# Queries placed per head, the end of one expert layer reordered, and a longer lead in the other

## The chip, the core and the metric

The kernel runs on one core of a Trainium2 chip. The metric is the device time of one execution in microseconds. Before the change it is 1217.89 us, the median of three runs (1216.88 to 1222.16).

## What is computed

Four layers on x, 4 x 256 rows of 256 features (1024 tokens in 8 tiles of 128), in float32:

```python
# layer 0, attention: per token, 16 heads of x against 16 heads of ctx; residual
# layer 0, ffn: rmsnorm, causal attention (16 heads of 128), o_w; then 16 experts of 176, top 4,
#               plus a shared expert of 352; silu(g) * u, then down; residual
# layer 1, attention (this is what `attend` computes):
kv = (cond @ Wkv + bkv).reshape(1, -1, 2, H, hd)          # H = 16 heads of hd = 16
q = _fq_sym(q * scale, axis=-1); k = _fq_sym(k, axis=-1); v = _fq_sym(v, axis=2)
attn = softmax(einsum('bhqd,bhkd->bhqk', q, k)); attn = _fq_unsigned(attn, axis=-1)
out = einsum('bhqk,bhkd->bhqd', attn, v) @ Wp + bp         # all 1024 tokens against all 1024
# layer 1, ffn: 32 experts of 96, top 8 kept up to a share of 0.8, silu(g) * u, then down; residual
```

_fq_sym rounds to 127 steps on either side of zero, _fq_unsigned to 255 steps. Layernorms stand between the layers.

## The kernel before

**An expert layer** (`Experts`, `Route`). All experts' rows are laid one behind another and cut into chunks of 128 rows: 25 chunks in the first layer (`routed_layer`), 24 in the second (`threshold_layer`). Every token goes through every chunk, and a routing row multiplies the result by the token's weight for that expert. A step is one chunk for one half of the tokens (A or B_, 512 each): `gate_up` (12 matmuls: six for the gate, six for up), later `down` (six more). float32 is split into a high and a low part, so a chunk has to be loaded by SP into one of two raw buffers (`load`), split by ScalarE (`split_hi`) and GpSimd (`split_lo`) into a slot; `gate_up` waits for `w_lo` of its chunk. 8 slots are shared and the second layer has 3 more. The order of steps is made in `Experts.__init__` (L1253): with LEAD = 5 the first five steps are half A of chunks 0 to 4, then A and B_ alternate, B_ five chunks behind. `late_tails(hold)` says after which step which `down` comes. All engines walk the same steps, each in its own order of instructions (`on_scalar`, `on_tensor`, `on_vector`, and `if i == ...` for the rest); the order is written out by hand, and the engines meet at semaphores.

**Routing** (`Route`). For each half: `logits` on TensorE into `ps_x`, `take_logits`, `turn_logits`, `subtract_top` (VectorE, reads `ps_x`), `exponential` (ScalarE, loads the exponential's table), `probabilities`, `keep` and `weigh` (VectorE), `turn_weights` (TensorE), `take_rows` (ScalarE), `store` (SP, to DRAM, and SP waits until it has landed), and then `load_rows` per step, two DMAs on SP that spread one or two experts' rows over the partitions into one of four row slots. SP's queue holds the loads of weight chunks, this store and these row loads, in program order.

**The end of the first expert layer** also makes the second attention's operands (`KeysValues`): the last half's sums are turned back (`turn_tiles`), added, normed (`ask_root`, `root_on_scalar`, `scale_and_shift`, `norm_on_*`), turned (`turn_back`), split (`hi`, `lo`), projected to queries (`project_q`), rounded (`quantise_q`) and turned by pairs of heads (`turn_queries`). Before the change `turn_queries` uses two banks of half a bank's width in turn: TensorE turns four blocks, ScalarE (even pairs) or VectorE (odd pairs) copies them out, eight rounds per half.

**The attention** (`attend`). 8 tiles of 128 queries x 16 heads = 128 steps. Step i: TensorE `scores` (two matmuls of 128 x 512) into one of three buffers, VectorE's maximum, GpSimd's `shift`, ScalarE's exponential (128 x 1024), SP's DMA transpose, and six steps later `weigh` on TensorE. GpSimd also places the next tile's query of the same head (`place_q`), one per step. TensorE waits once per tile, at head 0, for the whole next tile:

```python
                    if h == 0:                                   # L2172
                        if t == 0:
                            pe.wait_ge(q_first, 1)
                        else:
                            pe.wait_ge(q_ready, t)
```

## Time and profile before

| | us |
|---|---|
| median of three runs | 1217.89 |
| the profiled execution | 1217.83 |
| its span, first to last instruction | 1216.0 |
| TensorE busy with matmuls, mean granted clock | 1042.7 (86%), 0.941 |
| VectorE, ScalarE, GpSimd busy | 770.1, 607.2, 347.9 |
| first expert layer | about 485 to 772 |
| attention of layer 1 | about 772 to 968 |
| second expert layer | about 969 to 1216 |
| a group of six gate, up or down matmuls at full clock | 1.40 |

A profile row gives start, duration, engine, line (L2180 is line 2180 of the kernel), operation and tiles; in brackets stands how long the engine was idle before it and what ended that. SPq is SP's DMA queue. The granted clock is a share of TensorE's full speed: 1.00 is 2.4 GHz, 0.50 is 1.2 GHz, and a mean between them is a stretch that had both.

### The profile page before, as it was taken

How to read it: one execution, taken by the hardware profiler on the slowest of the kernel's cores; microseconds unless marked ns; L12 is line 12 of the kernel's file. 1: busy time of each engine (PE TensorE's matmuls, PEld its weight loads, DVE VectorE, ACT ScalarE, POOL GpSimd, SP SyncE). 2: the span in 40 equal slices, each digit the busy share in tenths (PEclk: the TensorE clock that was granted, in tenths of full speed). 3: DMA queues.
4: the chain of work that ended last, by engine and by line, in shares of the span. 5: the costliest groups of instructions: out<-in, count | busy, mean ns of one | idle time of the engine just before them, and what ended most of it. 6: DMA issues, size and time to landing. Idle time of an engine off the chain costs nothing. (4 is left out here: it accounts for less than half of the span.)

```text
span 1216.0 us, 17172 instructions
## 1 busy us (share of the span) xinstructions
PE 1042.7 (86%) x5964; PEld 828.2 (68%) x5964; DVE 770.1 (63%) x1326; ACT 607.2 (50%) x1214; POOL 347.9 (29%) x501
## 2 busy tenths in 40 slices
PE   3999459999999998699999996677777777999997
PEld 1787348888888887477777875344545555788886
DVE  4699956565665655655664456788888665544444
ACT  4222046555565553644345443688888654333332
POOL 0122124322343222223312211366675131112110
PEclk9999769999999999799999997799898888999999
DMA  3000010010100000333333210399988822333321
GB/s 123 14 9 1 1 63 16 21 35 34 34 20 15 34 9 2 104 106 97 97 112 100 86 37 1 80 182 175 190 178 170 162 72 88 122 117 101 113 81 54
DMA packets 163107, 92.83 MB, mean 76 GB/s; under 512 B 140000, under 2 KB 141664, under 8 KB 162784
## 3 DMA queue, kind: packets, MB, share of 16 engines
q1 hardware_dynamic: 163040, 91.97, 29.2%
q8 instruction: 38, 0.62, 0.2%
q14 instruction: 29, 0.24, 0.1%
HBM read 57.07 MB, written 1.31 MB: 48 GB/s over the span
## 5 line engine op out<-in xcount | busy, mean ns | idle before, releaser
L2244 DVE TENSOR_REDUCE qa_top<-qa_s 128x1 f32<-128x1024 f32 x128 | 151.9, 1219 | 27.1 <-PE qa_s L2180 26.3
L2269 ACT ACTIVATE qa_e<-qa_s,qa_shift,kv_sq 128x1024 int16<-128x1024 f32 x128 | 153.1, 1204 | 26.6 <-POOL qa_shift L2148 25.9
L1328 POOL TENSOR_TENSOR moe_slot<-moe_raw,moe_slot 128x768 fp32r<-128x768 f32 x41 | 76.3, 1862 | 267.8 <-ACT moe_slot L1317 267.8
L2180 PE MATMUL qa_s<-kv_k_parts,hid 128*128 128x512 bf16 x256 | 83.0, 410 | 39.8 <-ACT qa_e L2269 21.3
L856 PE MATMUL ca_proj<-fT,ca_w 128*128 128x512 f32 x384 | 99.6, 407 | 3.2 <-DVE ca_w L966 3.2
L1358 PE MATMUL rb_moe_acc<-rb_moe_a,moe_slot 128*128 128x512 f32 x300 | 79.3, 401 | 8.9 <-DVE rb_moe_a L1404 8.7
L1377 DVE TENSOR_TENSOR tb_moe_m<-tb_moe_ps_u,tb_moe_gated 128x512 f32<-128x512 f32 x48 | 33.2, 691 | 80.8 <-PE tb_moe_ps_u L1339 73.6
L770 POOL TENSOR_TENSOR ca_e<-ca_e,ca_inv 128x128 f32<-128x128 f32 x64 | 25.6, 401 | 204.2 <-DVE ca_inv L1021 204.1
L1377 DVE TENSOR_TENSOR rb_moe_m<-rb_moe_ps_u,rb_moe_gated 128x512 f32<-128x512 f32 x50 | 34.5, 690 | 77.0 <-PE rb_moe_ps_u L1339 46.0
L856 PEld LDWEIGHTS ca_proj<-fT,ca_w 128*128 128x128 f32 x384 | 70.7, 192 | 18.1 <-DVE ca_w L966 3.6
L1339 PE MATMUL rb_moe_ps_g<-fT,moe_slot 128*128 128x512 f32 x300 | 79.8, 401 | 0.0
L1339 PE MATMUL rb_moe_ps_u<-fT,moe_slot 128*128 128x512 f32 x300 | 78.2, 396 | 1.2 <-DVE rb_moe_m L1377 1.2
L1398 ACT ACTIVATE tb_moe_a<-tb_moe_m 128x512 fp32r<-128x512 f32 x48 | 30.1, 632 | 94.1 <-PE tb_moe_acc L1358 74.2
L1398 ACT ACTIVATE rb_moe_a<-rb_moe_m 128x512 fp32r<-128x512 f32 x50 | 31.5, 631 | 89.8 <-DVE rb_moe_m L1388 81.1
L1358 PEld LDWEIGHTS rb_moe_acc<-rb_moe_a,moe_slot 128*128 128x128 f32 x300 | 56.3, 191 | 25.4 <-DVE rb_moe_a L1404 13.2
L2127 POOL TENSOR_SCALAR hid<-kv_q_parts,qa_side 128x128 bf16<-128x128 bf16 x112 | 68.0, 607 | 10.1
L1339 PEld LDWEIGHTS rb_moe_ps_u<-fT,moe_slot 128*128 128x128 f32 x300 | 56.3, 188 | 15.1 <-DVE rb_moe_m L1377 1.6
L1339 PEld LDWEIGHTS rb_moe_ps_g<-fT,moe_slot 128*128 128x128 f32 x300 | 55.7, 190 | 12.1 <-POOL moe_slot L1328 0.3
L902 PEld LDWEIGHTS ca_o<-ca_pT,ca_v 128*128 128x128 f32 x384 | 51.8, 189 | 13.3 <-DVE ca_oT L1005 6.2
L902 PE MATMUL ca_o<-ca_pT,ca_v 128*128 128x256 f32 (+1 forms) x384 | 53.8, 276 | 7.8 <-DVE ca_oT L1005 7.7
L881 PE MATMUL ca_s<-ca_k,ca_q 128*128 128x128 f32 (+1 forms) x384 | 59.1, 292 | 0.0
L443 PE MATMUL ha_psS<-ha_qk_prod,ident_sb 128*128 128x256 f32 x256 | 59.0, 390 | 0.0
(340 smaller groups left out, 2382.7 us busy)
## 6 DMA issues: line engine op xcount, KB each, us to landing
moe_raw<-in_rb_moe_w SPq DMA_DIRECT2D x25, 384.0 KB, 3.6
moe_raw<-in_tb_moe_w SPq DMA_DIRECT2D x24, 384.0 KB, 3.2
ca_raw<-in_ca_w SPq DMA_DIRECT2D x8, 768.0 KB, 4.3
tb_moe_rows<-tb_moe_routes SPq DMA_DIRECT2D x32, 192.0 KB, 2.9
rb_moe_rows<-rb_moe_routes SPq DMA_DIRECT2D x40, 128.0 KB, 3.0
tb_moe_rows<-tb_moe_routes SPq DMA_DIRECT2D x32, 128.0 KB, 3.0
ca_raw_o<-in_ca_wo SPq DMA_DIRECT2D x8, 256.0 KB, 2.6
tb_moe_rows<-tb_moe_routes SPq DMA_DIRECT2D x32, 64.0 KB, 2.7
```

The costliest lines, as they stand in the source:

```text
L856: ins = nc.tensor.matmul(b[:], w[x][:, m, ch, h * DH:(h + 1) * DH], c.fT[y][:, ch, half * HALF:(half + 1) * HALF], start=(n + ch == 0), st ...
L881: ins = nc.tensor.matmul(ps_s[k][:, c0:c0 + n_keys], qh[x][:, h, q0:q0 + P], kh[y][:, h, b * S:b * S + n_keys], start=False, stop=(tile == ...
L902: ins = nc.tensor.matmul(ps_o[:, h, q0:q0 + n_q], v[x][:, 2 * b + tile, h * DH:(h + 1) * DH], pT[k][y][:, c0:c0 + n_q], start=(tile == 0 a ...
L1328: self.c.nc.gpsimd.tensor_tensor(self.w(p, 1), self.memory.raw[p % 2][:], f32(self.w(p, 0)), ALU.subtract).then_inc(self.w_lo.sem, 1)
L1339: ins = nc.tensor.matmul(out, self.w(p, x)[:, c0:c0 + P], c.fT[y][:, ch, cols_of(h)], start=(n + ch == 0), stop=(n == 2 and ch == NC - 1))
L1358: ins = nc.tensor.matmul(self.acc[h][ch][:], self.w(p, x)[:, c0:c0 + P], self.a[j % self.n_a][y][:], start=(p == 0 and n == 0), stop=False ...
L1377: self.c.nc.vector.tensor_tensor(self.m[i % self.n_m][:], self.ps_u[:], self.gated[i % 2][:], ALU.mult).then_inc(self.m_done.sem, 1)
L1398: self.c.nc.scalar.activation(self.a[j % self.n_a][0][:], self.m[j % self.n_m][:], ACT.Copy).then_inc(self.a_hi.sem, 1)
L2127: return engine.tensor_scalar(a.q_now[t % 2][:, heads, :], a.q_parts[:, pairs, tokens(t)], side[:, r:r + 1], None, ALU.mult)
L2180: ins = nc.tensor.matmul(ps_s[i % 3][:, half * HALF:(half + 1) * HALF], a.q_now[t % 2][:, h, :], a.k_parts[:, h // 2, half * HALF:(half + ...
L2244: nc.vector.tensor_reduce(top[:, i % 4:i % 4 + 1], ps_s[i % 3][:], AX.X, ALU.max, negate=True).then_inc(top_done, 1)
L2269: nc.scalar.activation(e[i % n_e][:], ps_s[i % 3][:], ACT.Exp, bias=shift[:, i % 4:i % 4 + 1], scale=a.sq[:, t, h:h + 1], accum_out=total[ ...
```

## The change

1. **Attention:** `place_q` raises `q_ready` for each head, and `scores` waits for its own head's query of the tile.
2. **Queries turned:** four banks instead of two, each with two pairs of heads side by side; 32 transposes follow one another, and ScalarE and VectorE copy 1024 columns, two copies each per half instead of four of 512.
3. **First expert layer, start:** a dummy root first on ScalarE; the first weight split behind the norm; the second half's routing from step 4 to step 1 on, the first half's turned weights from step 2 to step 3. Logits of half B_ now wait for `shifted`, and turning the weights waits for both halves' `shifted`.
4. **First expert layer, end:** values 4 to 7 turned and copied later, dummy root and dummy exponential, the first half's query copies behind the second half's norm.
5. **Second expert layer:** the lead is 8 instead of 5, hold 7 instead of 6, one more buffer m; routing steps and row loads are moved to fit. The number of slots is 11 before and after.

```diff
-        for s in range(n + self.LEAD):
+        for s in range(n + lead):
             if s < n:
                 self.steps.append((s, A))
-            if s >= self.LEAD:
-                self.steps.append((s - self.LEAD, B_))
+            if s >= lead:
+                self.steps.append((s - lead, B_))
...
     def logits(self, pe, h):
         if h:
-            pe.wait_ge(self.row_done, self.k0 + h)
+            pe.wait_ge(self.shifted, self.k0 + h)
...
     def turn_weights(self, pe, h):
         pe.wait_ge(self.weighted, self.k0 + h + 1)
+        pe.wait_ge(self.shifted, self.k0 + 2)
+        if h:
+            pe.wait_ge(self.row_done, self.k0 + h)
...
     def turn_queries(self, pe, h, banks):
         pe.wait_ge(self.q_rows_ready, 3 * h + 3)
+        if h:
+            pe.wait_ge(self.q_by_act, 2 * h)
+            pe.wait_ge(self.q_by_dve, 2 * h)
         for n in range(NPAIR):
-            if n >= 2:
-                by = self.q_by_dve if n % 2 else self.q_by_act
-                pe.wait_ge(by, h * NPAIR // 2 + n // 2)
-            ps = banks[n % 2][:].bitcast(BF16)
+            ps = banks[n // 2][:].bitcast(BF16)
...
+    def turned_queries(self, engine, h, m, banks):
+        engine.wait_ge(self.q_turned, 4 * h + m + 1)
+        return (self.q_parts[:, 2 * m:2 * m + 2, cols_of(h)],
+                banks[m][:].bitcast(BF16).rearrange("p (n t) -> p n t", n=2))
...
+        for m in (0, 2):
+            dst, src = self.turned_queries(act, h, m, banks)
+            self.c.nc.scalar.activation(dst, src, ACT.Copy).then_inc(self.q_by_act, 1)
...
+        q_banks = [(moe.ps_g[0], moe.ps_g[1], moe.ps_u, moe.acc[h][0]) for h in range(2)]
...
# routed_layer, ScalarE: start
+                nc.scalar.activation(dummy[:], c.ones[:, 0:1], ACT.Sqrt)
                 squares(A)
                 root_on_scalar(act, c, r0 + 1, A)
-                moe.split_hi(act, 0)
                 route.split_gate_hi(act)
                 to.norm_on_scalar(act, 0, A, c.hid, kv.z_first[A], c.rms, None)
+                moe.split_hi(act, 0)
...
+                    elif i == 1:
+                        route.take_logits(act, B_)
                     elif i == 2:
+                        route.exponential(act, B_)
+                    elif i == 3:
                         route.take_rows(act, A)
...
# routed_layer, ScalarE: end
                 moe.take_sums(act, B_)
-                for n in range(3, NT):
-                    kv.take_values(act, n, x)
-                kv.take_queries_act(act, A, moe.acc[A])
+                nc.scalar.activation(dummy[:], c.ones[:, 0:1], ACT.Sqrt)
+                kv.take_values(act, 3, x)
+                kv.take_values(act, 4, x)
                 root_on_scalar(act, c, r0 + 4, B_)
                 to.norm_on_scalar(act, 3, B_, c.x, kv.z[B_], c.rstd, c.shift)
+                kv.take_values(act, 5, x)
+                kv.take_queries_act(act, A, q_banks[A])
                 to.hi(act, 3, B_, moe.acc[B_])
-                kv.take_queries_act(act, B_, moe.acc[B_])
+                for n in (6, 7):
+                    kv.take_values(act, n, x)
+                nc.scalar.activation(dummy[:], c.ones[:, 0:1], ACT.Exp)
+                kv.take_queries_act(act, B_, q_banks[B_])
...
# routed_layer, TensorE: end
-                for n in range(3, NT):
-                    kv.turn_values(pe, n, x)
+                kv.turn_values(pe, 3, x)
                 moe.summed.wait(pe, 2 * NC)
                 to.turn_tiles(pe, B_, moe.acc[B_])
-                kv.turn_queries(pe, A, moe.acc[A])
+                kv.turn_values(pe, 4, x)
+                kv.turn_values(pe, 5, x)
+                kv.turn_queries(pe, A, q_banks[A])
                 to.turn_back(pe, 3, kv.z[B_], moe.acc[B_])
...
# attend
-                        ins = place_q(nc.gpsimd, t + 1, slice(h, h + 1), slice(h // 2, h // 2 + 1), h % 2)
-                        if h == H - 1:
-                            ins.then_inc(q_ready, 1)
+                        place_q(nc.gpsimd, t + 1, slice(h, h + 1), slice(h // 2, h // 2 + 1), h % 2).then_inc(q_ready, 1)
...
-                    if h == 0:
-                        if t == 0:
-                            pe.wait_ge(q_first, 1)
-                        else:
-                            pe.wait_ge(q_ready, t)
+                    if t == 0:
+                        pe.wait_ge(q_first, 1)
+                    else:
+                        pe.wait_ge(q_ready, (t - 1) * H + h + 1)
...
# threshold_layer
-                      first_slot=8, tails=late_tails(6), n_m=9, n_a=4, more_slots=3)
+                      first_slot=8, tails=late_tails(7), n_m=10, n_a=4, lead=8, more_slots=3)
...
# threshold_layer, SP (store(A) and rows 0 to 3 stay at step 5)
+                    elif i in (7, 8):
+                        for j in (2 * i - 10, 2 * i - 9):
+                            moe.load_rows(sp, j)
+                    elif i == 9:
+                        moe.load_rows(sp, 8)
                         route.store(sp, B_)
+                        for j in range(9, 12):
+                            moe.load_rows(sp, j)
+                    elif 10 <= i < N - 2:
                         moe.load_rows(sp, i + 2)
...
# threshold_layer, TensorE (weights of A turned at step 5, not 3; of B_ at 8, not 7)
                     elif i == 3:
-                        route.turn_weights(pe, A)
-                    elif i == 4:
                         to.wait_split(pe, 5)
                         route.logits(pe, B_)
+                    elif i == 4:
+                        route.turn_logits(pe, B_)
                     elif i == 5:
-                        route.turn_logits(pe, B_)
-                    elif i == 7:
+                        route.turn_weights(pe, A)
+                    elif i == 8:
                         route.turn_weights(pe, B_)
```

## Rows read from the trace of the kernel before

**Rows 1.** Stretches: start:end, length, busy of each engine, clock, DMA share, GB/s.

```profile
736.00:772.00 36.00, 18.05 (x116) 14.37 (x114) 19.66 (x53) 12.12 (x22) 1.29 (x3) 0.64 0.00 0
772.00:968.00 196.00, 145.75 (x1296) 89.62 (x1296) 160.17 (x162) 162.40 (x274) 112.47 (x255) 0.92 0.87 172
983.00:1035.00 52.00, 40.84 (x163) 30.82 (x164) 29.84 (x104) 24.64 (x36) 12.85 (x7) 0.85 0.29 87
```

**Rows 2.** Waits in the attention: us in total, times, longest.

```profile
PE qa_s L2180 <- POOL hid L2127: 13.4, 7, 2.1
SPq L2138 <- ACT qa_e L2269: 89.5, 103, 6.7
```

**Rows 3.** Timeline at the first change of tile, every engine but SP.

```profile
794.19 0.60 POOL L2127 TENSOR_SCALAR hid<-kv_q_parts,qa_side 128x128 bf16<-128x128 bf16 x1
...
794.45 1.20 ACT L2269 ACTIVATE qa_e<-qa_s,qa_shift,kv_sq 128x1024 int16<-128x1024 f32 x1
...
794.85 0.60 PE L2180 MATMUL qa_s<-kv_k_parts,hid 128*128 128x512 bf16 x2 [2.11 <-POOL hid L2127]
...
795.50 2.35 DVE L2244 TENSOR_REDUCE qa_top<-qa_s 128x1 f32<-128x1024 f32 x2 [1.93 <-PE qa_s L2180]
...
797.12 1.21 ACT L2269 ACTIVATE qa_e<-qa_s,qa_shift,kv_sq 128x1024 int16<-128x1024 f32 x1 [1.37 <-POOL qa_shift L2148]
```

**Rows 4.** Timeline of SP's queue in the attention.

```profile
798.13 1.26 SPq L2138 DMA_TRANSPOSE kf<-qa_e  x1
...
817.18 5.32 SPq L2138 DMA_TRANSPOSE kf<-qa_e  x4
822.60 5.33 SPq L2138 DMA_TRANSPOSE vf<-qa_e  x4
```

**Rows 5.** The transposes' line: duration ns min/median/max, first and last start.

```profile
L2138 SPq DMA_TRANSPOSE vf<-qa_e x64: 1231/1260/2282, 776.8 to 956.9; - x64
L2138 SPq DMA_TRANSPOSE kf<-qa_e x64: 1231/1262/2593, 782.3 to 963.6; - x64
...
DMA to landing us min/median/max: 2.7/2.8/5.6
```

**Rows 6.** Timeline at the end of the first expert layer.

```profile
741.41 0.75 DVE L1131 TENSOR_TENSOR x_res<-x_res,rb_moe_acc 128x256 f32<-128x256 f32 x2 [1.58 <-PE rb_moe_acc L1117]
...
747.75 1.28 ACT L1074 ACT_TABLE_LOAD   x1
...
751.62 1.97 PE L1175 MATMUL rb_moe_acc<-ident_sb,vf 128*128 128x128 f32 x8 [3.83 <-ACT vf L1158]
755.05 5.13 PE L1789 MATMUL rb_moe_acc<-kv_wq,fT 128*128 128x256 f32 x24 [1.46 <-ACT fT L1183]
```

**Rows 7.** Copies out of the turned banks: duration ns, first and last start.

```profile
L1759 ACT ACTIVATE kv_k_parts<-rb_moe_ps_x x8: 1002/1006/1006, 643.8 to 677.0; 128x1024 bf16<-128x1024 bf16 x8
...
L1843 DVE COPY kv_q_parts<-rb_moe_acc x8: 418/424/425, 744.7 to 770.6; 128x512 bf16<-128x512 bf16 x8
```

**Rows 8.** Timeline at the start of the first expert layer.

```profile
490.32 1.72 DVE L1086 TENSOR_TENSOR rms<-stat 128x4 f32<-128x4 f32 x1
...
518.50 0.34 SPq L1485 DMA_DIRECT2D rb_moe_routes<-out_t  x1
520.16 3.17 SPq L1304 DMA_DIRECT2D rb_moe_rows<-rb_moe_routes  x6
...
528.49 0.85 ACT L1317 ACTIVATE moe_slot<-moe_raw 128x768 fp32r<-128x768 f32 x1 [1.61 <-DMA moe_raw<-in_rb_moe_w]
```

**Rows 9.** Timeline at the start of the second expert layer.

```profile
1005.84 1.03 PE L1529 MATMUL tb_moe_ps_x<-ident_sb,tb_route_weights 128*32 128x128 f32 x4 [6.09 <-DVE tb_route_weights L1596]
...
1025.89 4.59 PE L1358 MATMUL tb_moe_acc<-tb_moe_a,tb_moe_slot 128*128 128x512 f32 x12 [4.93 <-DVE tb_moe_a L1404]
...
1041.50 0.42 SPq L1292 DMA_DIRECT2D moe_raw<-in_tb_moe_w  x1
...
1046.08 0.85 ACT L1317 ACTIVATE moe_slot<-moe_raw 128x768 fp32r<-128x768 f32 x1 [4.16 <-DMA moe_raw<-in_tb_moe_w]
```

More of the change, by code:

```diff
@@ L1236 @@
 class Experts:
-    LEAD = 5
     ROW_SLOTS = 4
     def __init__(self, c, ctx, name, memory, order, spans, n_shared, first_slot, tails, n_m, n_a,
-                 more_slots=0):
+                 lead=5, more_slots=0):
         self.c, self.name, self.memory, self.order, self.spans, self.n_shared = c, name, memory, order, spans, n_shared
@@ L1823, in turn_queries @@
         pe.wait_ge(self.q_rows_ready, 3 * h + 3)
+        if h:
+            pe.wait_ge(self.q_by_act, 2 * h)
+            pe.wait_ge(self.q_by_dve, 2 * h)
         for n in range(NPAIR):
-            if n >= 2:
-                by = self.q_by_dve if n % 2 else self.q_by_act
-                pe.wait_ge(by, h * NPAIR // 2 + n // 2)
-            ps = banks[n % 2][:].bitcast(BF16)
+            ps = banks[n // 2][:].bitcast(BF16)
             for i in range(TH):
-                ins = self.c.nc.tensor.transpose(ps[:, i * P:(i + 1) * P], self.pair_rows(n, h * TH + i),
-                                                 self.c.ident_bf[:])
-            ins.then_inc(self.q_turned, 1)
+                c0 = (n % 2) * HALF + i * P
+                ins = self.c.nc.tensor.transpose(ps[:, c0:c0 + P], self.pair_rows(n, h * TH + i), self.c.ident_bf[:])
+            if n % 2:
+                ins.then_inc(self.q_turned, 1)
+    def turned_queries(self, engine, h, m, banks):
+        engine.wait_ge(self.q_turned, 4 * h + m + 1)
+        return (self.q_parts[:, 2 * m:2 * m + 2, cols_of(h)],
+                banks[m][:].bitcast(BF16).rearrange("p (n t) -> p n t", n=2))
     def take_queries_act(self, act, h, banks):
-        for n in range(0, NPAIR, 2):
-            act.wait_ge(self.q_turned, h * NPAIR + n + 1)
-            self.c.nc.scalar.activation(self.q_parts[:, n, cols_of(h)], banks[0][:].bitcast(BF16)[:, 0:HALF],
-                                        ACT.Copy).then_inc(self.q_by_act, 1)
+        for m in (0, 2):
+            dst, src = self.turned_queries(act, h, m, banks)
+            self.c.nc.scalar.activation(dst, src, ACT.Copy).then_inc(self.q_by_act, 1)
     def take_queries_dve(self, dve, h, banks):
-        for n in range(1, NPAIR, 2):
-            dve.wait_ge(self.q_turned, h * NPAIR + n + 1)
-            self.c.nc.vector.tensor_copy(self.q_parts[:, n, cols_of(h)], banks[1][:].bitcast(BF16)[:, 0:HALF]
-                                         ).then_inc(self.q_by_dve, 1)
+        for m in (1, 3):
+            dst, src = self.turned_queries(dve, h, m, banks)
+            self.c.nc.vector.tensor_copy(dst, src).then_inc(self.q_by_dve, 1)
 def routed_layer(c, memory, to, kv):
@@ L1932, in _ @@
                         route.exponential(act, A)
+                    elif i == 1:
+                        route.take_logits(act, B_)
                     elif i == 2:
+                        route.exponential(act, B_)
+                    elif i == 3:
                         route.take_rows(act, A)
[L1935 to L1939 removed]
+                    elif i == 6:
                         route.take_rows(act, B_)
@@ L2307, in _ @@
                             moe.load_rows(sp, j)
-                    if 6 <= i < 8:
-                        for j in (2 * i - 8, 2 * i - 7):
-                            if moe.steps[j][1] == A:
-                                moe.load_rows(sp, j)
-                    if i == 8:
+                    elif i in (7, 8):
[3 more added lines that the diff above has]
+                        moe.load_rows(sp, 8)
                         route.store(sp, B_)
-                        for j in range(at[0, B_], i + 2):
-                            if j >= 8 or moe.steps[j][1] == B_:
-                                moe.load_rows(sp, j)
-                    if i >= 8 and i + 2 < N:
+                        for j in range(9, 12):
+                            moe.load_rows(sp, j)
+                    elif 10 <= i < N - 2:
                         moe.load_rows(sp, i + 2)
@@ L2439, in _ @@
                         route.keep(dve, step)
+                    elif i == 3:
                         route.weigh(dve, step, A)
```

41 lines of the change are left out of this document (18 added, 23 removed).

## Prediction

> **What bounds the kernel now.** I read the table by stretch first, then the waits, then the timelines where a wait names a changed line. The kernel is one long chain through TensorE, and TensorE is full nearly everywhere except in the places that the diff touches [rows 1]: the end of the first expert layer (736 to 772 us: 18.05 us busy of 36, clock 0.64), the attention (772 to 968), and the first steps of the second expert layer (983 to 1035: 40.84 of 52). So four places can move: the ramp of the first expert layer, its end, the attention, the ramp of the second layer. In the steady part of either layer the same matmuls remain, and I cost it at nothing.
>
> **Attention.** At each of the seven changes of tile, TensorE's score waits for GpSimd's last placed query, 13.4 us in all [rows 2]. [Rows 3] show the first: GpSimd places head 15's query from 794.19 to 794.79, the score starts at 794.85 after 2.11 us, VectorE reduces it from 795.50, and ScalarE's exponential starts at 797.12, 1.37 us late. With a wait per head the placed query is 16 heads old, so the next limit is the score buffer three heads back: head 13's exponential, two before the one at 794.45. The score comes about 1.5 us earlier and ScalarE's gap closes. Seven gaps of 1.37 make 9.6 us. That is what this edit would bring if ScalarE and VectorE set the pace.
>
> I don't think they do. Each exponential is turned by one DMA transpose, issued on SP's queue. The exponential that starts at 794.45 has ended by 795.76, yet its transpose starts at 798.13 [rows 3, 4]: SP is 2.4 us behind, in the middle of ScalarE's gap. Four transposes start in 822.60 - 817.18 = 5.42 us, so one in 1.355 us when they follow each other [rows 4], while ScalarE takes 1.20 per head [rows 3]. It isn't the wait for the transpose four earlier: that lands after 2.8 us [rows 5]. The 128 transposes start from 776.8 to 963.6 [rows 5], 186.85 us for 127 intervals; 127 x 1.355 is 172.1. The other 14.75 us I split by setting each start beside the end of its exponential (128 pairs, first and last in rows 5). In 19 intervals the transpose starts within 0.12 us of that end, so SP waited for work: they hold 5.6 us of excess. In the rest SP had work; 9.2 us of excess lies there, nearly all of it in 13 long transposes (the longest 2.3 to 2.7 us) that the change doesn't touch. So the attention can gain at most 5.6 us; the first few heads, which fill the queue, keep 0.4. I take **5.2 us**, bounds 1 (the backlog doesn't hold) and 9.6.
>
> Against this stands one row: the waits view books 89.5 us of SP waiting for the exponential [rows 2]. If SP really had that much slack, all 9.6 us would come. I weigh the start times higher. The Trainium skill's "DMA: Bandwidth & Descriptors", section "Latency and other measured facts", gives 261 GB/s for a DMA transpose. One of 128 x 1024 two-byte elements would then take an estimated 1.0 us, faster than ScalarE, and by that page the whole 9.6 us would come; the trace, with 1.355 us, disagrees.
>
> **End of the first layer.** The chain before: rows of the first half's queries ready at 739.84; turned tiles of half B added from 741.41, because five turns of values and their copies stand ahead; root asked at 744.75; ScalarE still copies queries, loads a table for 1.28 us at 747.75 [rows 6] and takes the root at 749.04; turning back starts at 751.62, the projection at 755.05 [rows 6]. After: one turn of values stands ahead, so the adds start when VectorE is free, 739.85 (1.55 earlier) and the root is asked at 743.2. The table is already loaded and no copies stand ahead: root at 743.25, rstd and shift 1.2 us later, norms until 745.8, turning back at 745.85. Then ScalarE has one values copy and two query copies of 1024 columns ahead of the high parts; such a copy takes 1.006 [rows 7], so it is free at 748.2, while the first turned bank is there at 747.0: 1.2 us is given back. High and low parts take 1.9, the projection starts at 750.1 instead of 755.05. The last turning and copying was eight rounds between two engines, from 765.65 until VectorE's last copy at 771.04 [rows 7]; now 32 transposes run without a wait, at the slow clock's 0.13 us 4.2, and a copy of 0.8 behind them: 5.0 instead of 5.4. Sum **5.3 us**, bounds 3.5 (all copies in the way) and 7.5 (TensorE idles less and the projection, 5.13 us [rows 6], partly gets full clock back).
>
> The removed table load is 1.28 us by the row, and the root follows at once. The Trainium skill's "ScalarE: Activation LUTs", section "What ACT_TABLE_LOAD costs", adds 1.38 us of drain to each load; by that page this part would gain an estimated 6.7 instead of 5.3. The trace doesn't show the drain.
>
> **Ramp of the first layer.** The root's table load (1.28 us) goes ahead, hidden in 8 us in which ScalarE waits. The weight split behind the norm moves GpSimd's part away from VectorE's last root step, which took 1.72 us instead of 0.16 beside it [rows 8]. Both make 2.6 us; but GpSimd's split now lies beside VectorE's split of the gate (two SBUF operands), which I charge 0.8. 1.8 us are left at the first product. The second half's logits (1.4 us) fill a wait that was there. What it costs: the weights of half A are turned one step later and behind the second half's logits. Their store was at 518.50, and the loads of routing rows from 520.16 [rows 8]; I get 521.6 and 523.2. SP has one queue: six row loads (3.17 us) stand ahead of the next weight chunk, which lands some 5 us after its issue (523.4 to 528.49, where ScalarE already waited 1.61 [rows 8]), now at 531. ScalarE waits for it with the gates of the next step behind: stalls of 0.8, 1.5 and 0.5 on TensorE. Gained 1.8 and about 1.0 from the filled wait, paid 2.8: **0**, bounds -2.5 and +3.
>
> **Ramp of the second layer.** Before, TensorE waits 6.09 us for the weights of half A and 4.93 for the first low part [rows 9]; the lower clock behind both costs another 2.8 (twelve matmuls in 4.59 [rows 9] where full clock takes 2.9; a group of six 1.1 more): 13.8 us. After, eight first-half steps run before any of the second. I walk it with 1.40 us per group of six, 2.9 for keep and 2.0 for weigh. The second "up" of step 4 waits for VectorE, held by keep: 2.05. Turning the weights waits at step 5 for the second half's shifted logits: 1.35. The rows are then copied at 1011.9, where they were at 1007.5. The store takes 1.65, eight row loads 4.2: the load of chunk 8 goes out at 1017.9 and lands after the 4.6 us of chunk 9's before (1041.50 to 1046.08 [rows 9]), at 1022.5. Split by ScalarE 0.84 and GpSimd 1.85: ready at 1025.2. But chunk 8 is now needed at step 8, **before** any second-half step, and TensorE is there at 1016.9: a wait of 8.35 us that wasn't there, with 1.3 of lower clock behind it. 13.05 us against 13.8: **0.8 us** gained, bounds -3 and +5. The late lead is thus paid back by a load queued behind a store. Slots are no issue: chunk 11's slot was last read four steps before.
>
> **Sum.** 5.2 + 5.3 + 0 + 0.8 = 11.3 us. The profiled run took 1217.83 us (span 1216.0 and 1.8 around it), the median of three is 1217.89: forecast **1206.5 us**. A change under 0.5% (6.1 us) can't be told from none.
>
> **Rivals.** (1) SP has slack as the 89.5 us say: the attention gains 9.6, and 3 from low clock behind the gaps: 13 instead of 5.2, time 1198.5 to 1200. (2) No stall at chunk 8, because the load lands early or the routing is quicker than I walk: the ramp gains most of 13.8, time about 1196. (3) Slower: the stall isn't one but three. Chunks 9 and 10 also come through SP behind row loads that wait for routed products, which wait for ScalarE, which waits for the chunk before. If each costs TensorE 7 us as chunk 8 does, and the first ramp its 2.5, it is 11.3 - 14 - 2.5 - 1: about 1224. It decides from the point at which chunk 10 lands after TensorE has ended step 9; in my walk it lands at 1032.3 and is needed after 1038, so it has 6 us to spare. (4) Same: the backlog of SP absorbs the attention's gain (1 of 5.2) and the ramps lose 2.5: 1213. That the edit doesn't do what it says is excluded for the waits; it is code.
>
> **Chances.** Forecast 0.60 (its own range 1203 to 1211), rival 1 0.13, rival 2 0.05, rival 4 0.14, rival 3 0.08. The range reaches over rivals 1 and 4: 1198.5 to 1214. Faster: 0.60 + 0.13 + 0.05 = 0.78; same 0.14; slower 0.08.
>
> **What would show it.** No wait of a score for GpSimd; transposes at 1.355 us with hardly an idle interval, the 128 spanning about 181.5 us, and ScalarE's gaps moved to other heads rather than gone. The projection 24 matmuls long starting some 5 us sooner after the last down products. In the second layer one wait of TensorE of 8 us ahead of step 8, ended by GpSimd's split, the load behind eight row loads on SP. Wrong would be: an attention shorter by over 8 us (SP wasn't the bound), or a second ramp without that wait.

## The result, and the profile after

The changed kernel takes 1209.44 us, the median of eight runs (1208.52 to 1214.17), where the kernel before took 1217.70 in eight runs beside it (1214.02 to 1222.21). The ratio is 0.9935, with a 95% interval of 0.9911 to 0.9958: 7.9 us less, between 5 and 11. The profiled execution took 1208.96 us with a span of 1207.2 (before: 1217.83 and 1216.0).

I cut both spans at four landmarks that every kernel of this study has: the first TensorE row of the first expert layer, its last down products, the first score, the first output projection. All later verdicts use this table as well as the whole times, because single executions of one kernel differ by 5 us and more, and the landmarks tell where.

| stage, us | before | after | forecast gain | gain in this pair |
|---|---|---|---|---|
| up to the first expert layer | 485.29 | 485.06 | - | 0.2 |
| first expert layer to its last down | 248.03 | 251.22 | 0 | -3.2 |
| last down to first score | 39.45 | 32.51 | 5.3 | 6.9 |
| attention | 196.64 | 190.93 | 5.2 | 5.7 |
| output projection and second expert layer | 246.6 | 247.5 | 0.8 | -0.9 |

The table by stretch, after, over the first two of the stretches of [rows 1] (columns as there). The third stretch is moved by the 9 us that the kernel is now ahead. The attention ends at 959.72 now, so the second stretch also holds 8 us of the output projection.

```profile
736.00:772.00 36.00, 20.09 (x136) 16.45 (x134) 24.66 (x56) 12.94 (x22) 3.33 (x6) 0.73 0.00 1
772.00:968.00 196.00, 148.55 (x1338) 93.41 (x1338) 163.50 (x180) 164.12 (x277) 113.75 (x255) 0.94 0.89 177
974.00:1026.00 52.00, 40.13 (x159) 29.63 (x158) 31.66 (x97) 25.61 (x37) 14.61 (x8) 0.83 0.30 94
```

The end of the first expert layer is fuller and its clock went from 0.64 to 0.73. The second ramp is no fuller than it was: 40.13 us busy of 52, where 40.84 stood.

**Attention.** The waits view of after (us in total, times, longest) has no wait of a score's matmul for the placed query any more (weight loads, which run ahead, still show it).

```profile
PE qa_s L2191 <- ACT qa_e L2280: 22.9, 47, 1.8
DVE qa_top L2255 <- PE qa_s L2191: 21.1, 39, 2.9
PEld qa_o L2211 <- DMA kf<-qa_e: 19.9, 24, 2.7
```

The third line stood at 7.2 us and 12 times in the kernel before: weighing now waits more for the transposes. ScalarE's exponential waits for GpSimd's shift 18.9 us in all (31 times), where it was 25.9 us (38 times): the 9.6 us of the seven gaps are gone, and 2.6 of them are back at other heads. SP's queue in after, which answers to [rows 4]:

```profile
800.54 6.72 SPq L2152 DMA_TRANSPOSE kf<-qa_e  x4
807.35 5.32 SPq L2152 DMA_TRANSPOSE vf<-qa_e  x4
812.76 5.32 SPq L2152 DMA_TRANSPOSE kf<-qa_e  x4
818.17 5.33 SPq L2152 DMA_TRANSPOSE vf<-qa_e  x4
```

Group follows group: 812.76 - 807.35 = 5.41 us for four, 1.35 each, as before, and now with hardly a gap. The group of 6.72 holds one of the long transposes. All 128 start within 181.7 us (772.37 to 954.10), where the forecast said 181.5. Counted as in the forecast, SP waited for an exponential in 8 of the 127 intervals, with 0.8 us of excess over 1.355 us each; before it was 19 and 5.6 us. The waits view still books 99.5 us of SP waiting for the exponential (89.5 in [rows 2]), so it doesn't measure SP's slack.

**The end of the first layer**, timeline of after, answering to [rows 6, 7]:

```profile
740.38 1.28 ACT L1969 ACT_TABLE_LOAD   x1
...
742.71 0.75 DVE L1131 TENSOR_TENSOR x_res<-x_res,rb_moe_acc 128x256 f32<-128x256 f32 x2
...
746.09 0.21 ACT L1074 ACTIVATE stat<-stat 128x4 f32<-128x4 f32 x1 [3.18 <-DVE stat L1143]
...
752.62 4.64 PE L1791 MATMUL rb_moe_acc<-kv_wq,fT 128*128 128x256 f32 x24 [2.26 <-ACT fT L1183]
...
762.73 1.89 PE L1833 MATMUL rb_moe_ps_g<-ident_bf,kv_rows 128*128 128x128 bf16 x16 [5.35 <-DVE kv_rows L1820]
...
766.36 0.69 DVE L1850 COPY kv_q_parts<-rb_moe_acc 128x1024 bf16<-128x1024 bf16 x1 [1.01 <-PE rb_moe_acc L1833]
```

Counted from the last down products (736.28, before 733.32), the projection starts after 16.34 us instead of 21.73.

**The first ramp**, answering to [rows 8]:

```profile
489.52 0.16 DVE L1086 TENSOR_TENSOR rms<-stat 128x4 f32<-128x4 f32 x1
...
491.57 1.72 DVE L1537 TENSOR_TENSOR rb_route_g<-rb_route_gate,rb_route_g 128x32 fp32r<-128x32 f32 x1
...
522.43 0.34 SPq L1484 DMA_DIRECT2D rb_moe_routes<-out_t  x1
524.09 3.18 SPq L1303 DMA_DIRECT2D rb_moe_rows<-rb_moe_routes  x6
...
530.96 2.93 PE L1357 MATMUL rb_moe_acc<-rb_moe_a,moe_slot 128*128 128x512 f32 x6 [2.19 <-DVE rb_moe_a L1403]
...
533.68 1.78 PE L1338 MATMUL rb_moe_ps_g<-fT,moe_slot 128*128 128x512 f32 x6
...
538.65 1.65 PE L1357 MATMUL rb_moe_acc<-rb_moe_a,moe_slot 128*128 128x512 f32 x6 [1.41 <-DVE rb_moe_a L1403]
```

The slow last root step is gone (0.16 instead of 1.72 us), the split of the gate has taken its place beside GpSimd (1.72), and the store stands 3.9 us later.

**The second ramp**, answering to [rows 9]:

```profile
994.48 2.52 PE L1338 MATMUL tb_moe_ps_u<-fT,moe_slot 128*128 128x512 f32 x6 [2.06 <-DVE tb_moe_m L1376]
...
1002.42 0.60 PE L1531 MATMUL tb_moe_ps_x<-ident_sb,tb_route_weights 128*32 128x128 f32 x4 [1.47 <-DVE tb_route_probs L1552]
...
1003.67 0.34 SPq L1484 DMA_DIRECT2D tb_moe_routes<-out_t  x1
...
1005.54 3.98 SPq L1303 DMA_DIRECT2D tb_moe_rows<-tb_moe_routes  x8
...
1009.57 0.90 SPq L1291 DMA_DIRECT2D moe_raw<-in_tb_moe_w  x2
...
1016.97 2.93 PE L1338 MATMUL tb_moe_ps_g<-fT,moe_slot 128*128 128x512 f32 x6 [8.35 <-POOL moe_slot L1327]
1019.70 2.75 PE L1338 MATMUL tb_moe_ps_u<-fT,moe_slot 128*128 128x512 f32 x6
1022.26 2.98 PE L1357 MATMUL tb_moe_acc<-tb_moe_a,tb_moe_slot 128*128 128x512 f32 x12
```

One wait of 8.35 us ahead of step 8, ended by GpSimd's split of chunk 8, whose load stands behind a store and eight row loads.

### The profile page after: what moved, and what is told of

It reads as the page before. It is cut to its first block and busy times, and to the rows that moved or that the text cites. A ratio compares the mean times of both kernels' runs of the same rounds, so it can differ in the third digit from the quotient of the medians.

```text
span 1207.2 us, 17289 instructions
## 1 busy us (share of the span) xinstructions
PE 1039.8 (86%) x5964; PEld 825.5 (68%) x5964; DVE 773.9 (64%) x1322; ACT 607.5 (50%) x1214; POOL 348.3 (29%) x501
## 5 line engine op out<-in xcount | busy, mean ns | idle before, releaser
L2280 ACT ACTIVATE qa_e<-qa_s,qa_shift,kv_sq 128x1024 int16<-128x1024 f32 x128 | 153.0, 1201 | 20.7 <-POOL qa_shift L2162 18.9
L1327 POOL TENSOR_TENSOR moe_slot<-moe_raw,moe_slot 128x768 fp32r<-128x768 f32 x41 | 76.6, 1870 | 250.2 <-ACT moe_slot L1316 250.2
L2191 PE MATMUL qa_s<-kv_k_parts,hid 128*128 128x512 bf16 x256 | 80.4, 398 | 29.4 <-ACT qa_e L2280 22.9
L1376 DVE TENSOR_TENSOR tb_moe_m<-tb_moe_ps_u,tb_moe_gated 128x512 f32<-128x512 f32 x48 | 33.2, 692 | 81.2 <-PE tb_moe_ps_u L1338 73.2
L1338 PE MATMUL tb_moe_ps_g<-fT,moe_slot 128*128 128x512 f32 x192 | 52.0, 406 | 8.3 <-POOL moe_slot L1327 8.3
```

Source lines behind the costliest of these rows:

```text
L1327: self.c.nc.gpsimd.tensor_tensor(self.w(p, 1), self.memory.raw[p % 2][:], f32(self.w(p, 0)), ALU.subtract).then_inc(self.w_lo.sem, 1)
L1338: ins = nc.tensor.matmul(out, self.w(p, x)[:, c0:c0 + P], c.fT[y][:, ch, cols_of(h)], start=(n + ch == 0), stop=(n == 2 and ch == NC - 1))
L1376: self.c.nc.vector.tensor_tensor(self.m[i % self.n_m][:], self.ps_u[:], self.gated[i % 2][:], ALU.mult).then_inc(self.m_done.sem, 1)
L2191: ins = nc.tensor.matmul(ps_s[i % 3][:, half * HALF:(half + 1) * HALF], a.q_now[t % 2][:, h, :], a.k_parts[:, h // 2, half * HALF:(half + ...
L2280: nc.scalar.activation(e[i % n_e][:], ps_s[i % 3][:], ACT.Exp, bias=shift[:, i % 4:i % 4 + 1], scale=a.sq[:, t, h:h + 1], accum_out=total[ ...
```

## The experiments

| kernel | median us (runs) | ratio to before [95%] | first layer | its end | attention | second layer |
|---|---|---|---|---|---|---|
| wait_per_head | 1217.22 (12) | 0.9977 [0.9961, 0.9992] | 248.3 | 39.9 | 192.1 | 246.7 |
| half_before | 1219.51 (10) | 1.0000 [0.9981, 1.0019] | 249.6 | 38.6 | 193.9 | 247.5 |
| half_per_head | 1211.17 (6) | 0.9925 [0.9898, 0.9951] | 250.1 | 39.7 | 185.8 | 247.4 |
| second_layer_back | 1208.02 (6) | 0.9899 [0.9869, 0.9929] | 251.0 | 32.8 | 191.7 | 247.4 |
| first_routing_back | 1206.40 (6) | 0.9886 [0.9865, 0.9908] | 247.4 | 33.5 | 191.0 | 248.1 |
| loads_ahead | 1205.38 (5) | 0.9884 [0.9861, 0.9906] | 250.2 | 33.1 | 192.1 | 241.5 |
| first_load_ahead | 1212.00 (6) | 0.9948 [0.9921, 0.9976] | 252.2 | 33.3 | 190.0 | 245.5 |
| weigh_later | 1215.77 (10) | 0.9984 [0.9968, 1.0000] | 255.7 | 32.7 | 189.6 | 248.0 |
| weigh_later_loads | 1207.68 (5) | 0.9924 [0.9905, 0.9944] | 251.7 | 32.4 | 189.7 | 245.2 |
| all_fixed | 1205.02 (4) | 0.9886 [0.9857, 0.9914] | 247.4 | 33.1 | 193.6 | 245.8 |
| routing_back_loads | 1202.29 (6) | 0.9899 [0.9878, 0.9921] | 247.5 | 32.8 | 191.8 | 243.4 |
| no_dummy_root | 1207.92 (1) | - | 250.2 | 33.1 | 189.9 | 248.7 |

The stages are those of each kernel's profiled execution. There is one such execution per kernel, so a difference of a microsecond between two stages is within what the same code shows (the attention alone spreads over 4 us in kernels that share it). Each row of the ratio is against runs of the kernel before on the same chip (medians 1219.5, 1219.0 and 1217.1 in the three groups). What lies ahead of the first expert layer is the same code in all and took 484.3 to 488.6 us; that alone puts over 4 us of noise into a single whole time. The changed kernel's ratio is 0.9935 [0.9911, 0.9958], and second_layer_back, whose stages are the same within a microsecond, has 0.9899. So kernels with the change are set against each other by their stages: by the ratios only weigh_later, which is slower, stands clear of the changed kernel, and first_routing_back and loads_ahead barely do.

**The wait per head alone.**

```diff
-                        ins = place_q(nc.gpsimd, t + 1, slice(h, h + 1), slice(h // 2, h // 2 + 1), h % 2)
-                        if h == H - 1:
-                            ins.then_inc(q_ready, 1)
+                        place_q(nc.gpsimd, t + 1, slice(h, h + 1), slice(h // 2, h // 2 + 1), h % 2).then_inc(q_ready, 1)
...
-                            pe.wait_ge(q_ready, t)
...
+                        pe.wait_ge(q_ready, (t - 1) * H + h + 1)
```

> The kernel before with the placed query waited for head by head in the attention and nothing else of the change. Theory (the DMA transposes on SP's queue set the pace): 5.2 us less than before, about 1212.5, the 128 transposes spanning 181.5 us instead of 186.85, and ScalarE still idle some 0.15 us per head. Rival (the seven gaps of 1.37 us of ScalarE are the whole loss): 9.6 us less, about 1208, transposes spanning 177.

The stage fell by 4.6 us (196.64 to 192.06) and the transposes spanned 182.6 us (778.7 to 961.3), near the theory's 181.5 and far from 177. The whole time says 2.8 us less, with an interval of 1.0 to 4.8: the same sign, smaller, and the stage's value lies inside it, the theory's 5.2 just outside, the rival's 9.6 far outside. ScalarE waits 20.6 us in the stage, 0.16 us per head, where the theory had 0.15.

**Is it the transposes?** Both kernels with every transpose cut to half its columns:

```diff
-  sp.dma_start_transpose(pT[i % n_p].rearrange("p (n q) -> p n q", n=NT), e[i % n_e][:].bitcast(F16))
+  sp.dma_start_transpose(pT[i % n_p][:, 0:HALF].rearrange("p (n q) -> p n q", n=NT // 2), e[i % n_e][:, 0:HALF].bitcast(F16))
...
-  pT[i % n_p][:, n * P:(n + 1) * P]
+  pT[i % n_p][:, n % 4 * P:(n % 4 + 1) * P]
```

> The kernel before with each of the attention's 128 DMA transposes cut to its first 512 columns, the weighing matmuls reading that half twice; so half of the turned weights are left out, and the number of instructions on every engine is as before. Theory (the transposes on SP's queue bind, 1.355 us each, ScalarE needs 1.20 to 1.25 per head): the attention stage falls from 196.6 us by 8 to 14 us, to 183 to 189, what is left being ScalarE's pace and the seven waits for the placed query of 1.37 us. Rival (SP has slack): the stage stays within 1 us of 196.6.

> The same halved transposes (half of the turned weights left out), with the placed query waited for head by head. Theory: with the transposes out of the way the edit is worth the whole of the seven gaps, 9 to 10 us against half_before, where with full transposes it was worth 4.6: the stage at 174 to 179 us. Rival (4.6 us is what the gaps cost, VectorE or ScalarE takes the rest): again 4 to 5 us less than half_before.

I had expected halved transposes to take SP's queue out of the way. They don't: the line's view of half_per_head, with the same columns as [rows 5], and its queue show

```profile
L2138 SPq DMA_TRANSPOSE vf<-qa_e x64: 1188/1217/2207, 780.6 to 952.2; - x64
L2138 SPq DMA_TRANSPOSE kf<-qa_e x64: 1188/1217/2236, 786.2 to 957.5; - x64
```

```profile
797.12 5.20 SPq L2138 DMA_TRANSPOSE kf<-qa_e  x4
802.40 5.82 SPq L2138 DMA_TRANSPOSE vf<-qa_e  x4
```

1.217 us instead of 1.260 for half the data; the median interval between two starts is 1.310 us instead of 1.355. So the first expectation (8 to 14 us less in half_before) fell: 2.7. So did the second kernel's range, 174 to 179 us for the stage: it is 185.8. But the small cut turned out to be the sharper test. If the queue sets the pace, taking 0.045 us off each of 127 intervals takes 5.7 us off the kernel with the wait per head, and less off the kernel with the gaps. Measured: the transposes' span fell from 182.6 to 176.8 us with the wait per head (5.8) and from 186.8 to 185.0 without it (1.8). Without it, the intervals in which SP waited for an exponential went from 19 with 5.6 us of excess to 39 with 11.0 us over 1.310. And the edit that was worth 4.6 us of the stage is worth 8.2 here (193.9 to 185.8; whole times 1219.5 to 1211.2, 8.3, against 2.8 with whole transposes). The rival, in which another engine takes what the gaps give, has no reason for that. Each of the four stages is one execution; it is the spans of the transposes, the intervals and the whole times together that carry the reading. Halving also halves what the DMAs move, and the median time from issue to landing fell from 2.77 to 2.35 us, so the queue's own time isn't the only thing that changed; that the pace comes from the transposes is shown, that it is their issue and not their landing is not.

**The second expert layer put back.** Its function as before, with the waits of its routing as before, all else as changed.

```diff
-  tails=late_tails(7), n_m=10, n_a=4, lead=8, more_slots=3)
+  tails=late_tails(6), n_m=9, n_a=4, more_slots=3)
```

> The changed kernel with the second expert layer of before (lead 5, hold 6, nine buffers m, its routing steps and row loads), all else as changed. Theory (the longer lead gains in one place what it pays at the eighth chunk's load): within 1.5 us of the changed kernel, 1208 to 1210.5, with the 6.1-us wait for the weights and the 4.9-us wait for the first low part back and no 8.35-us wait. Rival (the longer lead is worth what its fewer waits look like, 5 us or more): 1214 or above.

247.4 us, against 247.5 with the longer lead; waits of 6.10 and 4.94 us are back, 8.35 is gone. Over all profiled kernels the second layer takes 246.6 to 247.5 with the old lead (five, mean 247.1) and 245.5 to 248.7 with the new one (five, mean 247.6). The longest part of the diff brings nothing that these profiles show, as the theory had it; the whole time, 1208.0, is in its range too, though the median of six runs that reach from 1203.1 to 1213.5 weighs little here.

**Two loads ahead of the store.**

```diff
                 for i in range(N):
-                    moe.loads_at(sp, i)
+                    if i not in (6, 7):
+                        moe.loads_at(sp, i)
                     if i == 5:
+                        moe.load(sp, 8)
+                        moe.load(sp, 9)
                         route.store(sp, A)
```

> The changed kernel with one edit: in the second expert layer SP issues the loads of chunks 8 and 9 ahead of the first half's store instead of behind the store and the first eight row loads. Theory (that queue place is the cause of the 8.35-us wait before step 8): the wait is gone, the first down product or the eighth step waits 1 to 2.5 us for the routed rows instead, 6 to 7 us less than the changed kernel, about 1203. Rival (the stall belongs to the routing, the rows come too late anyway and TensorE waits for them instead): the wait only changes its name, under 2 us less, about 1208.

Timeline of that kernel, SP's queue and TensorE:

```profile
1003.19 0.34 SPq L1484 DMA_DIRECT2D tb_moe_routes<-out_t  x1
1006.28 7.57 SPq L1303 DMA_DIRECT2D tb_moe_rows<-tb_moe_routes  x12
...
1011.09 1.66 PE L1338 MATMUL tb_moe_ps_u<-fT,moe_slot 128*128 128x512 f32 x6 [1.55 <-DVE tb_moe_m L1376]
...
1016.31 3.03 PE L1357 MATMUL tb_moe_acc<-tb_moe_a,tb_moe_slot 128*128 128x512 f32 x12 [3.56 <-DVE tb_moe_a L1403]
```

The wait of 8.35 us is gone; 1.55 and 3.56 stand in its place, the second for a product with the rows, which leave 0.7 us later (1006.28 against 1005.54, with the store 0.5 earlier: it now takes 3.09 us instead of 1.87 beside the load of chunk 9). The stage fell by 6.0. But three further kernels have the same edit and the same 3.56-us wait, and what follows it differs:

```profile
1020.25 5.49 PE L1357 MATMUL tb_moe_acc<-tb_moe_a,tb_moe_slot 128*128 128x512 f32 x12 [3.56 <-DVE tb_moe_a L1403]
```

```profile
1013.93 4.26 PE L1357 MATMUL tb_moe_acc<-tb_moe_a,tb_moe_slot 128*128 128x512 f32 x12 [3.57 <-DVE tb_moe_a L1403]
```

(all_fixed, then routing_back_loads; weigh_later_loads has 5.48 us behind 3.56.) Twelve matmuls in 5.49, 4.26 or 3.03 us: the granted clock was at its half level (1.2 GHz) behind the wait in two kernels, for part of them in the third, and hardly in loads_ahead. Over the four kernels the stage is 241.5 to 245.8, mean 244.0, against 247.6: the place in the queue is worth 3.6 us, not the 6.0 of the luckiest. That lies between the theory (6 to 7) and the rival (under 2): the queue place is the cause of the 8.35-us wait, but the rows' late arrival takes part of it back.

**The first layer's routing put back**, with the dummy root and the moved split kept.

```diff
# ScalarE; TensorE and VectorE alike
-                    elif i == 1:
+                    elif i == 4:
                         route.take_logits(act, B_)
...
-                    elif i == 3:
+                    elif i == 2:
                         route.take_rows(act, A)
```

> The changed kernel with the first expert layer's routing in the order of before (weights of the first half turned at step 2, second half's logits at step 4, and so on, with their waits of before); the dummy root first and the first weight split behind the norm stay. Theory (the later store holds back the row loads and the sixth chunk's load, which cost 5.1 us of the first ramp behind a gain of 1.9): 3 to 5 us less than the changed kernel, about 1205.5, first store at about 516.7. Rival (the loss lies in the products' slower clock or in the split of the gate beside GpSimd's, not in the order): the same as the changed kernel within 1 us.

```profile
520.26 0.34 SPq L1485 DMA_DIRECT2D rb_moe_routes<-out_t  x1
...
542.57 1.65 PE L1357 MATMUL rb_moe_acc<-rb_moe_a,moe_slot 128*128 128x512 f32 x6 [0.56 <-DVE rb_moe_a L1403]
```

Its first expert layer starts at 488.62, so the store comes 31.6 us behind that (37.4 in the changed kernel, 33.2 before), just as 516.7 meant. The stage fell to 247.4, and the two others with this order give 247.4 and 247.5. So the new order costs 3.2 us against the mean of the four kernels with the change's first ramp (250.7), and the dummy root with the moved split gains 1.6 against the mean of four kernels with the start of before (249.0). The size is the theory's. Its reason, the later store, isn't shown by this edit, which puts the whole order back; the next kernels ask for it.

**Which part of the order costs it?** Three kernels on that.

```diff
# first_load_ahead: SP, first expert layer
-                    moe.loads_at(sp, i)
+                    if i != 4:
+                        moe.loads_at(sp, i)
                     if i == 3:
+                        moe.load(sp, 6)
                         route.store(sp, A)
```

> The changed kernel with one edit in the first expert layer: SP issues the load of chunk 6 ahead of the first half's store instead of behind the store and six row loads. Theory (of the 3 to 4 us that the first ramp lost, ScalarE's 4.5-us wait for this chunk is the later part and the 2.2-us wait for the rows the earlier): the wait for the chunk and the stall of 1.4 us behind it go, the one for the rows stays; the stage of 251.2 us becomes 249 to 249.5. Rival (the rows alone are the loss): 251, no change.

252.2, a microsecond slower: neither the theory nor, quite, the rival. Its timeline:

```profile
529.64 0.69 DVE L1387 TENSOR_TENSOR rb_moe_m<-rb_moe_m,rb_moe_rows 128x512 f32<-128x512 f32 x1 [2.26 <-DMA rb_moe_rows<-rb_moe_routes]
...
531.84 1.85 DVE L1595 TENSOR_TENSOR rb_route_probs<-rb_route_probs,rb_route_mask 128x64 f32<-128x64 f32 x1
...
534.30 1.23 DVE L1403 TENSOR_TENSOR rb_moe_a<-rb_moe_m,rb_moe_a 128x512 fp32r<-128x512 f32 x1
...
535.58 2.93 PE L1357 MATMUL rb_moe_acc<-rb_moe_a,moe_slot 128*128 128x512 f32 x6 [4.82 <-DVE rb_moe_a L1403]
```

The wait for the chunk did go. But with the chunk there early, its split reaches GpSimd in the middle of VectorE's routing for the second half: L1595 takes 1.85 us where it takes 0.23 in the changed kernel, the low part, beside GpSimd's next operation (its add to x_res, L1908), 1.23 where it takes 0.68, and the down product waits 4.82 us instead of 2.19. Hence the next kernel, with these operations out of that place:

```diff
# weigh_later: VectorE, first expert layer
-                    elif i == 4:
+                    elif i == 5:
                         route.keep(dve, step)
                         route.weigh(dve, step, B_)
```

> The changed kernel with one edit in the first expert layer: on VectorE keep and weigh of the second half stand one step later, at step 5 instead of 4. Theory (these ten operations, 528.26 to 530.31 us, stand between the first routed product and its low part, and they, not the chunk's load, make the 2.19-us wait of the down product at 530.96): that wait shrinks to under 0.7 us and the first layer's stage of 251.2 us becomes 249 to 250. Rival (the rows' late arrival alone makes the wait): no change, 251.

> The changed kernel with keep and weigh of the second half one step later on VectorE, and three loads ahead of a store: chunk 6 in the first expert layer, chunks 8 and 9 in the second. Theory: the earlier load of chunk 6 cost time only because GpSimd's split then ran beside keep and weigh (a wait of 4.82 us where 2.19 was); with these a step later both gains come, the first stage at 247.5 to 249, the second layer at 241.5: 1201 to 1203 us. Rival (the split meets keep and weigh again one step later): first stage 251 to 252, 1204 to 1206.

```profile
532.23 1.67 PE L1357 MATMUL rb_moe_acc<-rb_moe_a,moe_slot 128*128 128x512 f32 x6 [0.95 <-DVE rb_moe_a L1403]
...
537.29 2.56 PE L1338 MATMUL rb_moe_ps_u<-fT,moe_slot 128*128 128x512 f32 x6 [2.00 <-DVE rb_moe_m L1376]
...
539.93 1.80 POOL L1327 TENSOR_TENSOR moe_slot<-moe_raw,moe_slot 128x768 fp32r<-128x768 f32 x1 [0.19 <-ACT moe_slot L1316]
540.11 1.70 DVE L1595 TENSOR_TENSOR rb_route_probs<-rb_route_probs,rb_route_mask 128x64 f32<-128x64 f32 x1
...
542.42 1.23 DVE L1403 TENSOR_TENSOR rb_moe_a<-rb_moe_m,rb_moe_a 128x512 fp32r<-128x512 f32 x1
543.70 2.93 PE L1357 MATMUL rb_moe_acc<-rb_moe_a,moe_slot 128*128 128x512 f32 x6 [3.85 <-DVE rb_moe_a L1403]
```

(weigh_later). The wait that I aimed at shrank from 2.19 to 0.95 us, so 1.24 of it was those operations; but now they meet the split of the late chunk, and the stage is 255.7 us, 4.5 more than the changed kernel. With the loads moved as well it is 251.7: the rival of that run (whose 1204 to 1206 us are missed too, 1207.7, since its second layer took 245.2 and not 241.5). Neither repair works; the order of before does. In first_routing_back VectorE's keep and weigh of the second half run from 543.1 to 545.1 us, with no split beside them; that this is the whole reason isn't shown.

**All together.** all_fixed takes first_routing_back, first_load_ahead's edit and loads_ahead's; routing_back_loads leaves out the middle one.

> The changed kernel with three edits: the first layer's routing in its order of before, its chunk 6 loaded ahead of the first store, and the second layer's chunks 8 and 9 loaded ahead of its first store. If the parts are independent, by the stages: 485.3 to the first expert layer, 247.0, 32.9, 191.4 and 241.5 make a span of 1198, about 1200 us for the run, 9 less than the changed kernel. If the parts eat into each other: 1203 or more.

> The changed kernel with the first layer's routing in its order of before and the second layer's chunks 8 and 9 loaded ahead of its first store. Theory (the two stages are independent, and the run of the kernel with a third edit beside these fell into low clock behind its waits by chance): 9 to 10 us less than the changed kernel by the stages, 247.4 for the first and 241.5 to 245.8 for the second: 1200 to 1204. Rival (an earlier finish of the first layer is paid back later in clock): 1205, as with one of the two alone.

1205.0 and 1202.3 us. The first stage is 247.4 and 247.5: chunk 6's earlier load brings nothing once the order is back. By the means of the stages routing_back_loads should be 3.2 + 3.6 = 6.8 us under the changed kernel's 1209.4. Its median is 7.1 under it, but the kernel before was faster beside it too (1217.1); by the ratios it is 4.4 us less, with intervals that overlap. Its median is the lowest of the study, but by the ratios it can't be told from loads_ahead alone.

**Without the dummy root** at the end of the first layer.

```diff
-                nc.scalar.activation(dummy[:], c.ones[:, 0:1], ACT.Sqrt)
                 kv.take_values(act, 3, x)
```

> The changed kernel without the dummy root at the end of the first expert layer, so that the real root loads its own table. Three cases for the stage from the last down products to the first score, 32.5 us with the dummy: ScalarE loads the table while it waits for VectorE's statistics, 3.2 us in which it is idle, and nothing changes; it loads behind that wait, and the stage grows by the 1.28 us of the load, to 33.8 (the forecast's price); it also drains, and the stage grows by 2.7, to 35.2. I expect the second.

```profile
740.20 1.28 ACT L1074 ACT_TABLE_LOAD   x1
744.23 0.20 ACT L1074 ACTIVATE stat<-stat 128x4 f32<-128x4 f32 x1 [2.75 <-DVE stat L1143]
```

The first case, not the one that I expected. The root's own load (L1074) runs at 740.20, as soon as ScalarE is free, and then ScalarE waits 2.75 us more for the root's data. The stage is 33.1 us, in the range of the others (32.4 to 33.5). So the dummy at this place brings nothing that this kernel's one profile shows.

## Why the prediction was right, point by point

1206.5 us was forecast, 1209.44 measured, inside its own range of 1203 to 1211. The sum was 11.3 us; by the means of the stages the change is worth 6.5 + 5.5 - 1.6 - 0.4 = 10.0, by the medians 8.3.

**Attention: right, with its reason.** 5.2 forecast; the eleven profiled kernels that wait per head with whole transposes give 189.6 to 193.6, mean 191.1, 5.5 less than the one profile of before (196.6). The starting times of the transposes weighed more than the 89.5 us that the waits view books [rows 2]: SP's waiting in the changed kernel shrank by 4.8 of its 5.6 us, and the halved transposes bear that out. Rival 1 is excluded, since wait_per_head's whole times allow at most 4.8 us. The Trainium skill's "DMA: Bandwidth & Descriptors", section "Latency and other measured facts", gives 261 GB/s for a DMA transpose, measured on one kernel. The trace disagrees here in a further way: a bandwidth would halve the time of half the data, and half the data takes 97% of the queue's time.

**End of the first layer: right in mechanism, one term too small.** Ten kernels give 32.4 to 33.5 us, mean 32.9, against 39.4 (four, 38.6 to 39.9): 6.5 instead of 5.3, inside the bounds. In the pair of profiles the projection starts 5.4 us earlier (forecast 4.95), it takes 0.5 less at a better clock (4.64 against 5.13), which I had only as a bound, and turning and copying takes 4.3 us instead of 5.4, where I had 5.0: the 32 transposes take 3.6 us (762.73 to 766.32), not 4.2, and VectorE's copy of 1024 columns behind them 0.69, not 0.8. One step was wrong though it did no harm: "the table is already loaded" was counted as the dummy's merit. The load of before lay on the path since query copies stood ahead of the root; with these gone it hides by itself. The Trainium skill's "ScalarE: Activation LUTs", section "What ACT_TABLE_LOAD costs", adds 1.38 us of drain to each load; neither trace shows it, and where the load hides it can't show.

**First ramp: the sign of the sum missed.** Forecast 0, means -1.6, the pair -3.2, just past the bound of -2.5. The step "gained 1.8" was good (1.6 measured). The step that failed is "gained ... about 1.0 from the filled wait, paid 2.8": the order costs 3.2 net where this made it 1.8. Counted by the same work done, TensorE is 1.8 us ahead of before at the third down product, where the forecast had 2.8, and 3.3 behind at the seventh. In between the three stalls, forecast at 0.8, 1.5 and 0.5 us, came as 2.19, 0.10 and 1.41 (3.7 in all), and the groups behind them ran about 1.9 us longer than at full clock: the down products at 530.96 took 2.72 us to the next group's start instead of 1.40, and the mean granted clock from 530.9 to 535.6 was 0.65. The forecast had no term for that. What I had missed among the stalls is that VectorE's keep and weigh of the second half now stand between the first routed product and its low part; of the 2.19-us wait they make at least 1.24. I had charged a meeting of VectorE and GpSimd only at the gate's split.

**Second ramp: the walk right, the clock behind it mis-sized.** The three waits were forecast at 2.05, 1.35 and 8.35 us and measured at 2.06, 1.47 and 8.35. That the third agrees to the hundredth is in part luck: on the time axis of before (this stage starts 9.7 us earlier now) TensorE stood at step 8 at 1018.3 instead of 1016.9, and the load went out at 1019.3 instead of 1017.9; both were 1.4 us later than walked. The result is -0.4 by the means (-0.9 in the pair) instead of +0.8, because the term "1.3 of lower clock behind it" is larger: the gate and the up group behind the wait start at 1016.97 and 1019.70 us, the down products at 1022.26: 5.29 us for two groups that take 2.8 at full clock, 2.5 more. Behind the first wait of 2.06 us the walk had no lower clock at all, and the two groups there (994.48 and 997.50) took 1.5 us more than at full clock. So the clock cost 4.0 us and not 1.3. Counted by the same work done, the changed kernel is 1.7 us behind the one before some 80 us into the stage and 0.9 at its end. Rival 2 fell, and rival 3 too: chunks 9 and 10 brought no wait.

The total is thus closer than its parts: the end of the first layer came out 1.2 us better and the two ramps together 2.8 us worse than forecast. The whole time came out 2.9 us above the forecast.

## What to carry to other kernels

A load that a reordering makes urgent has to be moved in its queue with it: the longer lead needed chunk 8 early and left its load behind a store and eight row loads, which cost all that the lead gained (247.6 us against 247.1 without it, and 244.0 with the loads moved). Before an engine's gap is counted as gain, look at whether the next stage's queue is behind in the middle of that gap. Where a stage's value is a few microseconds and whole times scatter by as much, cut the profiles at common landmarks and average over all kernels that share the stage.

## What the runs showed of the hardware

- A DMA transpose of 128 x 512 two-byte elements keeps SP's queue 1.217 us, one of 128 x 1024 keeps it 1.260: between these two sizes nearly all of it doesn't depend on the size.
- ScalarE's table load goes ahead of the wait of the activation that needs it: at 740.20, 4.0 us before its root ran.
- A small operation of VectorE with two SBUF operands (128 x 64) took 1.70 and 1.85 us instead of 0.23 where it started beside GpSimd's split of a chunk; both times it ended 0.08 us after the split did. The low part of 128 x 512 took 1.23 instead of 0.68 beside GpSimd's add to x_res.
- Behind the same wait of 3.56 us the same twelve matmuls took 3.03, 4.26, 5.48 and 5.49 us in four kernels: whether the granted clock falls to the half level behind a wait is not settled by the wait's length alone. What settles it stays open.
